# A recurrent attention's added states kept with the head outside, and written with a step

## The chip, the cores and the metric

The kernel runs on the 8 cores of one Trainium2 chip. Each core takes 16 of the 128 batches (512 tokens of 128 values) through the whole network and writes its own part of the output; the cores exchange nothing. The metric is the device time in microseconds of the slowest core, as the median over several executions. A core has a matmul engine (TensorE, in the profile PE, its weight loads PEld), a vector engine (VectorE, DVE), an activation engine (ScalarE, ACT), GpSimd (POOL) and SyncE (SP). All data are fp32.

## The reference, cut to what matters

Two blocks follow one another, each a residual attention and a residual mixture of experts behind a modulation by a condition vector. The change lies in the second block's attention, a recurrence over 32 steps with 16 heads of 8 values:

```python
def step(carry, inp):
    h_kk, h_kv = carry
    qt, kt, vt, ft, bt = inp
    fexp = jnp.exp(ft)[..., None, None]
    bkt = bt[..., None] * kt
    h_kk = fexp * h_kk + jnp.einsum('bhi,bhj->bhij', bkt, kt)
    h_kv = fexp * h_kv + jnp.einsum('bhi,bhj->bhij', bkt, vt)
    A = h_kk + diag_lamb
    qs = cg_solve(A, qt, CG_ITERS)
    ot = jnp.einsum('bhi,bhij->bhj', qs, h_kv)
    return ((h_kk, h_kv), ot)
```

What a step adds to the two 8x8 states of a head is an outer product of `bkt` with `vt` and with `kt`: 8 x 16 = 128 values a head and token. The state after a step is a sum of all earlier additions, each weighted by the product of the forget factors since. Behind the recurrence come a gate, a normalization, a projection, and the second block's experts.

## The kernel before, in words

A core's 512 tokens are four tiles of 128 (4 batches of 32 steps each); two tiles make a chunk, and there are two chunks, `c` = 0 and 1. The first block's attention runs first. Then the phase called mixing runs all the rest; each engine's order of work is a list written out by hand, so an instruction that waits holds everything listed behind it on its engine. The experts are 68 numbered units (two matmul pairs, a SiLU, a product, a down projection) woven between.

The recurrence is done without a loop over time. Per tile `n` of a chunk:

- `m_span` (line 1923, VectorE) makes a scan of the forget factors, 128x512; `m_blocks` (ScalarE, four copies with a scale, one instruction for each batch) spreads it into `blocks`, for each head a 128x128 matrix from tokens to tokens with the four batches on the diagonal.
- `m_added` (line 1905, VectorE) makes the additions, the outer product of `bk` (beta times the key) with `kv` (value and key), 128 partitions x 2048 elements, in `U_`. There are two of them a chunk, four in all. `bk` and `kv` lie with the head innermost (16 heads in a row).
- `m_states` (line 1131, TensorE) multiplies, head by head, `blocks` of the head (stationary) by the head's 128 values of `U_` (moving) and so gets all states after all steps. Chunk 0 does this in eight pieces of 4 heads, chunk 1 in four pieces of 8, each chunk in two places in PSUM in turn: a piece waits until ScalarE has copied out the piece before last (`m_keep`, written through the helper on line 1314), and the first piece of a tile waits for `m_blocks` and `m_added` of the tile. A matmul call on fp32 operands stands in the profile as two instructions, so a piece is 8 instructions in chunk 0 and 16 in chunk 1.
- `m_diagonal` (line 1935, VectorE) waits for the chunk's last copy and adds lambda; an elimination of the 8x8 systems follows (lines 1941, 1947, 1969, 1977), a back substitution (2006, 2012, 2018) and the products of the solution with the states (line 2032, two halves), all on VectorE; `m_summed` (line 1143, TensorE) sums those products over i in 16 instructions, and the gate (line 2039), the normalization and the projections follow.

Around chunk 0's states, the list of VectorE is: span, added for tile 0; span, added for tile 1; maximum (1823), subtraction (1827), sum (1832), reciprocal, probabilities and four weighted products (1844) of chunk 1's other attention, `k`; the query; then the diagonal and elimination of chunk 0, woven with the small steps of chunk 1. ScalarE's list there is: blocks of tiles 0 and 1, copies of pieces 0 and 1, the exponential of the `k` attention of chunk 1 (with a load of its table), copies 2 to 7. TensorE's is: the eight pieces of chunk 0, then the transposed sums of the weighted products (line 1069, `prod` stationary, the identity moving), projections, forget factors (line 1108), the pieces 0 to 2 of chunk 1, `m_summed` of chunk 0, piece 3 of chunk 1, and the projection of chunk 0.

Around chunk 1's states, VectorE's list is: the end of the elimination of chunk 0, added for tile 0, span of tile 1, right side, first back step, added for tile 1, back substitution with the query of chunk 1 between, the two products of line 2032, and the gate.

Of the kernel before, what the change touches and what calls it, by code (L numbers as in the profile page):

```python
# [23 lines left out]
P = 128  # L24
# [580 lines left out]
NC = 2  # L605
# [3 lines left out]
H1, D1 = 16, 8  # L609
# [39 lines left out]
ADDED = D1 * 2 * D1  # L649
# [57 lines left out]
def mixing_phase(nc, ctx, dram, ps, w, loaded, loaded_early, late, arena, x1, attention, out):  # L707
# [13 lines left out]
    def each(place, shape):  # L721
        return [place(shape) for _ in range(CHUNKS)]
# [54 lines left out]
    bk = each(arena, [P, D1, SYS])  # L777
    gT = each(arena, [D1, CH])
    gate = each(arena, [P, CH])
    U_ = arena([P, NC, ADDED, H1])  # L780
    fm = arena([P, NC, H1, N])
    query = each(arena, [P, D1, SYS])
    room = each(arena, [P, max(t * (D1 - k) + (D1 - 1 - k - t) * (D1 - k - t) for k, t in enumerate(TOP_ROWS)), SYS])
# [1 line left out]
    blocks = w13[:].rearrange("p e t h -> p (e t h)")[:, 0:NC * H1 * P].rearrange("p (u h b n) -> p u h b n", u=NC, h=H1, b=GB)  # L785
# [101 lines left out]
    def pieces(c, piece):  # L887

        heads = PIECE_HEADS[c]
        n, first = piece * heads // H1, piece * heads % H1  # L890
        return n, first, heads, STATES[c][piece % 2]

    def last_piece(c, n):
        return (n + 1) * H1 // PIECE_HEADS[c] - 1
# [4 lines left out]
    def split_n(ap):  # L899
        return ap.rearrange("p j (n h) -> p j n h", n=NC)  # L900
# [16 lines left out]
    def tensor(pe):  # L917
# [193 lines left out]
        def m_states(c, piece):  # L1111

            n, first, heads, state = pieces(c, piece)
            if first == 0:
                pe.wait_ge(*m_act[c].done(f"db{n}"))
                pe.wait_ge(*m_dve[c].done(f"U{n}"))
            if piece >= 2:

                pe.wait_ge(*m_act[c].done(f"kept{piece - 2}"))
            elif c == 0:  # L1120

                pe.wait_ge(*(g_dve[c].done("span0") if piece else m_act[c].done("q")))
            elif piece == 0:

                pe.wait_ge(*m_act[c].done("k"))
            else:

                pe.wait_ge(*m_act[c].done("v"))
                pe.wait_ge(*g_dve[c].done("span0"))
            for h in range(heads):  # L1130
                last = nc.tensor.matmul(state[:, h, :], blocks[:, n, first + h].rearrange("p b n -> p (b n)"), U_[:, n, :, first + h],  # L1131
                                        start=True, stop=True)
            last.then_inc(m_pe[c](f"st{piece}"), 1)

# [88 lines left out]
        def then():  # L1223
# [30 lines left out]
            m_gate(0)  # L1254
            m_forgets(0, 1)
            m_states(0, 0)
            m_states(0, 1)
            m_states(0, 2)
            m_states(0, 3)
            m_states(0, 4)  # L1260
# [393 lines left out]
    def vector(dve):  # L1654
        tt, ts, stt, red = nc.vector.tensor_tensor, nc.vector.tensor_scalar, nc.vector.scalar_tensor_tensor, nc.vector.tensor_reduce
# [242 lines left out]
        def m_added(c, n):  # L1898

            dve.wait_ge(*m_dve[c].done("bk"))  # L1900
            dve.wait_ge(*m_act[c].done("v"))
            if c:
                dve.wait_ge(*m_pe[c - 1].done(f"st{last_piece(c - 1, n)}"))
            terms = [P, D1, 2 * D1, H1]
            tt(U_[:, n].rearrange("p (i j) h -> p i j h", i=D1), split_n(bk[c])[:, :, n, :].unsqueeze(2).broadcast_to(terms),  # L1905
               split_n(kv[c])[:, :, n, :].unsqueeze(1).broadcast_to(terms), ALU.mult).then_inc(m_dve[c](f"U{n}"), 1)

        def m_query(c):
# [223 lines left out]
        def then():  # L2132
# [54 lines left out]
            m_beta_key(0)  # L2187
            m_span(0, 0)
            m_added(0, 0)
            m_span(0, 1)  # L2190
            m_added(0, 1)
            k_max(1)
            k_sub(1)
# [55 lines left out]
            next(first, None)  # L2249
            next(first, None)  # L2250
            m_added(1, 0)
            m_span(1, 1)
            m_rhs(0)
# [205 lines left out]
def block_pair(nc, dram, out):  # L2459

    with ExitStack() as ctx:
# [15 lines left out]

        ends, attention = attention_phase(nc, ctx, dram, ps, x1, Arena(shared), load_rest)
        mixing = mixing_phase(nc, ctx, dram, ps, w, loaded, loaded_early, late, Arena(shared), x1, ends, out)
        block = ctx.enter_context(nc.Block())  # L2480

# [48 lines left out]
```

## Time and profile before

| | |
|---|---|
| time, median of 3 runs | 314.18 us (313.12 to 327.41) |
| profiled execution, time | 312.83 us |
| profiled execution, span of the slowest core | 311.3 us (8 cores: 307.1 to 311.3) |
| TensorE busy | 262.2 us, 84% |
| VectorE busy | 200.5 us, 64% |
| ScalarE busy | 124.9 us, 40% |
| GpSimd busy | 56.7 us, 18% |

The busy share is an average over stages. What counts is which engine or wait ends last in the stage that is changed. TensorE's granted clock has two levels, 2.4 GHz (1.00) and 1.2 GHz (0.50).

### The profile page before, as it was taken

How to read it: one execution, taken by the hardware profiler on the slowest of the kernel's cores; microseconds unless marked ns; L12 is line 12 of the kernel's file. 1: busy time of each engine (PE TensorE's matmuls, PEld its weight loads, DVE VectorE, ACT ScalarE, POOL GpSimd, SP SyncE). 2: the span in 40 equal slices, each digit the busy share in tenths (PEclk: the TensorE clock that was granted, in tenths of full speed). 3: DMA queues.
4: the chain of work that ended last, by engine and by line, in shares of the span. 5: the costliest groups of instructions: out<-in, count | busy, mean ns of one | idle time of the engine just before them, and what ended most of it. 6: DMA issues, size and time to landing. Idle time of an engine off the chain costs nothing.

```text
span 311.3 us, 5636 instructions; the slowest of 8 cores (307.1 to 311.3 us)
## 1 busy us (share of the span) xinstructions
PE 262.2 (84%) x1745; PEld 215.2 (69%) x1745; DVE 200.5 (64%) x437; ACT 124.9 (40%) x266; POOL 56.7 (18%) x66
## 2 busy tenths in 40 slices
PE   5988679898899999998984997658964897899994
PEld 5844345657688978997972997318953786678893
DVE  1429669896774534658378689999577987502431
ACT  2001323434664565676045830335222342314743
POOL 4103332314021131114220000300001022102122
PEclk9999989999999999999999899956997799958999
DMA  6999910000000002100000000000000000000000
GB/s 162 303 340 313 332 66 2 2 2 2 2 1 2 0 3 40 26 0 0 2 1 1 2 0 2 0 1 0 2 0 1 0 0 4 0 0 19 0 1 20
DMA packets 7242, 12.89 MB, mean 41 GB/s; under 512 B 4023, under 2 KB 6173, under 8 KB 6445
## 3 DMA queue, kind: packets, MB, share of 16 engines
q1 hardware_dynamic: 7213, 12.53, 13.3%
q8 instruction: 15, 0.25, 0.3%
q14 instruction: 14, 0.11, 0.1%
HBM read 12.02 MB, written 0.51 MB: 40 GB/s over the span
## 4 chain that ended last, share of the span: by engine, by line
PE 50%; DVE 25%; issue 14%; ACT 5%; POOL 2%; DVEq 1%; DMA 1%; ACTq 0%; POOLq 0%
PE ps L1131 8%; PE ps L957 7%; PE ps L941 6%; PE ps L942 6%; DVE shared L548 3%; PE ps L258 3%; DVE shared L473 3%; DVE shared L467 3%; PE ps L218 2%; PE ps L1143 2%; PE ps L1069 2%; ACT shared L1314 2%; PE ps L975 1%; PE ps L326 1%; PE ps L1060 1%
## 5 line engine op out<-in xcount | busy, mean ns | idle before, releaser
L1661 DVE TENSOR_TENSOR p_hid<-p_sil,ps 128x256 f32<-128x256 f32 x68 | 27.9, 417 | 33.9 <-ACT p_sil L1314 33.1
L1314 ACT ACTIVATE p_sil<-ps 128x256 f32<-128x256 f32 x68 | 25.4, 384 | 38.5 <-PE ps L942 34.5
L1131 PE MATMUL ps<-shared,w_w 128*128 128x128 f32 x128 | 28.8, 398 | 7.6 <-DVE shared L1905 4.2
L1131 PEld LDWEIGHTS ps<-shared,w_w 128*128 128x128 f32 x128 | 26.6, 231 | 11.2 <-issue 10.1
L258 PE MATMUL ps<-shared 128*128 128x512 f32 x48 | 26.4, 685 | 2.1 <-ACT shared L399 1.3
L957 PEld LDWEIGHTS ps<-w_w,p_hid 128*128 128x128 f32 x144 | 21.0, 191 | 4.9 <-issue 3.3
L1314 ACT ACTIVATE p_scaled<-ps,p_cw 128x128 f32<-128x128 f32 x68 | 21.1, 366 | 6.7 <-PE ps L957 2.4
L957 PE MATMUL ps<-w_w,p_hid 128*128 128x128 f32 x144 | 21.9, 277 | 1.4 <-DVE p_hid L1661 1.4
L1314 ACT ACTIVATE shared<-ps 128x256 f32<-128x256 f32 (+4 forms) x28 | 12.3, 479 | 25.7 <-PE ps L975 9.1
L957 PEld LDWEIGHTS ps<-w_w_dn,p_hid 128*128 128x128 f32 x128 | 19.0, 195 | 4.8 <-issue 3.4
L941 PE MATMUL ps<-p_yT,w_w 128*128 128x256 f32 x72 | 21.9, 385 | 0.0
L957 PE MATMUL ps<-w_w_dn,p_hid 128*128 128x128 f32 x128 | 20.0, 282 | 2.0 <-DVE p_hid L1661 1.9
L942 PE MATMUL ps<-p_yT,w_w 128*128 128x256 f32 x72 | 21.4, 379 | 0.0
L941 PE MATMUL ps<-p_xnT,w_w_up 128*128 128x256 f32 x64 | 21.0, 411 | 0.0
L1595 POOL TENSOR_TENSOR p_res<-p_res,p_scaled 128x256 f32<-128x256 f32 x16 | 11.9, 746 | 48.6 <-ACT p_scaled L1314 48.5
L942 PE MATMUL ps<-p_xnT,w_w_up 128*128 128x256 f32 x64 | 20.3, 401 | 0.0
L1595 POOL TENSOR_TENSOR p_acc<-p_acc,p_scaled 128x256 f32<-128x256 f32 x16 | 13.8, 862 | 32.7 <-ACT p_scaled L1314 32.5
L1314 ACT ACT_TABLE_LOAD x13 | 16.7, 1283 | 3.5 <-PE ps L942 3.3
L258 PEld LDWEIGHTS ps<-shared 128*128 128x128 f32 x48 | 9.6, 219 | 11.3 <-issue 11.1
L942 PEld LDWEIGHTS ps<-p_yT,w_w 128*128 128x128 f32 x72 | 13.7, 190 | 1.8
L1069 PE MATMUL ps<-w_ident,shared 128*128 128x128 f32 x128 | 14.8, 275 | 0.0
L1069 PEld LDWEIGHTS ps<-w_ident,shared 128*128 128x128 f32 x128 | 14.6, 192 | 0.0
(234 smaller groups left out, 495.3 us busy)
## 6 DMA issues: line engine op xcount, KB each, us to landing
w_w<-w SPq DMA_DIRECT2D x1, 2304.0 KB
w_w_up<-w_up SPq DMA_DIRECT2D x1, 2048.0 KB
shared<-w_qkv SPq DMA_DIRECT2D x1, 1536.0 KB, 8.6
late<-early_rows SPq DMA_DIRECT2D x1, 1183.0 KB, 11.3
w_w<-w SPq DMA_DIRECT2D x1, 1152.0 KB
w_w_dn<-w_dn SPq DMA_DIRECT2D x1, 1024.0 KB
shared<-w_out SPq DMA_DIRECT2D x1, 512.0 KB, 10.5
w_own_heads<-own_heads SPq DMA_DIRECT2D x1, 256.0 KB
```

The lines of the kernel that those rows point to most:

```text
L258: last = nc.tensor.matmul(bank[:, j * 512:(j + 1) * 512], xnT[:, tile, :], w_qkv[:, part * INNER + j * 512:part * INNER + (j + 1) * 512], ...
L467: nc.vector.tensor_tensor(rc[:, i, :].rearrange("p (h f) -> p h f", f=HD), psum.rearrange("p (h f) -> p h f", f=HD), cos[:].unsqueeze(1).b ...
L473: nc.vector.tensor_tensor(rs[:, i, :].rearrange("p (h f) -> p h f", f=HD)[:, :, out], psum.rearrange("p (h f) -> p h f", f=HD)[:, :, other ...
L548: last = nc.vector.transpose(pbd[rows, :, rows], pr[rows, :, :])
L941: nc.tensor.matmul(bank[:, 0:CH], wa, x_in, start=True, stop=True)
L942: nc.tensor.matmul(bank[:, CH:2 * CH], wb, x_in, start=True, stop=True).then_inc(up, 1)
L957: last = nc.tensor.matmul(tile_(DOWN_BANKS[u // 2 % 2], n), tile_(hid[:, u % RING, :], n), weights, start=(which == 0 and n == 0), stop=(w ...
L1069: last = nc.tensor.matmul(tile_(M_BANK[c][0], n), prod[:, (n * H1 + o) * D:(n * H1 + o + 1) * D], ident[:], start=(o == 0), stop=(o == H1 ...
L1131: last = nc.tensor.matmul(state[:, h, :], blocks[:, n, first + h].rearrange("p b n -> p (b n)"), U_[:, n, :, first + h], start=True, stop= ...
L1314: return nc.scalar.activation(out_, in_, func, **kw)
L1595: tt(total, before, scaled[:, at % 2, :], ALU.add).then_inc(acc, 1)
L1661: tt(hid[:, u % RING, :], sil[:, u % RING, :], UP_BANK[u % RING][:, CH:2 * CH], ALU.mult).then_inc(mul, 1)
```

## The change

`U_` is laid out as tile, head, value instead of tile, value, head. The outer product computes the same elements in the same order (value outside, head inside), so its reads stay as they were; its writes, which were one contiguous run of 2048 elements, now step 128 elements (512 bytes) from one to the next, 16 times, and then start one element further. The matmul's moving operand, 128 elements with a step of 16 (64 bytes) before, is now 128 elements in a row. The number of instructions, their order, their waits and the size of `U_` stay.

```diff
--- before.py
+++ after.py
@@ -777,7 +777,7 @@
     bk = each(arena, [P, D1, SYS])
     gT = each(arena, [D1, CH])
     gate = each(arena, [P, CH])
-    U_ = arena([P, NC, ADDED, H1])
+    U_ = arena([P, NC, H1, ADDED])
     fm = arena([P, NC, H1, N])
     query = each(arena, [P, D1, SYS])
     room = each(arena, [P, max(t * (D1 - k) + (D1 - 1 - k - t) * (D1 - k - t) for k, t in enumerate(TOP_ROWS)), SYS])
@@ -1128,7 +1128,7 @@
                 pe.wait_ge(*m_act[c].done("v"))
                 pe.wait_ge(*g_dve[c].done("span0"))
             for h in range(heads):
-                last = nc.tensor.matmul(state[:, h, :], blocks[:, n, first + h].rearrange("p b n -> p (b n)"), U_[:, n, :, first + h],
+                last = nc.tensor.matmul(state[:, h, :], blocks[:, n, first + h].rearrange("p b n -> p (b n)"), U_[:, n, first + h, :],
                                         start=True, stop=True)
             last.then_inc(m_pe[c](f"st{piece}"), 1)
 
@@ -1902,7 +1902,7 @@
             if c:
                 dve.wait_ge(*m_pe[c - 1].done(f"st{last_piece(c - 1, n)}"))
             terms = [P, D1, 2 * D1, H1]
-            tt(U_[:, n].rearrange("p (i j) h -> p i j h", i=D1), split_n(bk[c])[:, :, n, :].unsqueeze(2).broadcast_to(terms),
+            tt(U_[:, n].rearrange("p h (i j) -> p i j h", i=D1), split_n(bk[c])[:, :, n, :].unsqueeze(2).broadcast_to(terms),
                split_n(kv[c])[:, :, n, :].unsqueeze(1).broadcast_to(terms), ALU.mult).then_inc(m_dve[c](f"U{n}"), 1)
 
         def m_query(c):
```

## Rows read from the trace of the kernel before

**Rows 1.** The page's list of groups: instructions, then busy us, mean ns of one, idle before.
```profile
L1131 PE MATMUL ps<-shared,w_w 128*128 128x128 f32 x128 | 28.8, 398 | 7.6 <-DVE shared L1905 4.2
...
L1069 PE MATMUL ps<-w_ident,shared 128*128 128x128 f32 x128 | 14.8, 275 | 0.0
```

**Rows 2.** The timeline of 164 to 194 us: start, us, engine, what, count, idle before.
```profile
164.01 1.12 PE L1108 MATMUL ps<-shared,w_same_batch 128*128 128x512 f32 x2
...
167.42 2.27 DVE L1905 TENSOR_TENSOR shared<-shared 128x2048 f32<-128x2048 f32 x1
...
170.84 14.34 PE L1131 MATMUL ps<-shared,w_w 128*128 128x128 f32 x64 [3.35 <-ACT w_w L1314]
...
174.13 0.69 DVE L1827 TENSOR_TENSOR shared<-shared 128x512 f32<-128x512 f32 x1
174.81 0.60 ACT L1314 ACTIVATE late<-ps 128x512 f32<-128x512 f32 x1 [0.80 <-PE ps L1131]
175.42 1.28 ACT L1314 ACT_TABLE_LOAD   x1
...
177.45 1.07 DVE L1832 TENSOR_REDUCE shared<-shared 128x32 f32<-128x512 f32 x1 [2.62 <-ACT shared L1314]
...
182.49 2.35 DVE L1844 TENSOR_TENSOR shared<-shared 128x1024 f32<-128x1024 f32 x2
...
185.00 7.32 PE L1069 MATMUL ps<-w_ident,shared 128*128 128x128 f32 x64
185.33 0.60 ACT L1314 ACTIVATE late<-ps 128x512 f32<-128x512 f32 x1 [1.15 <-PE ps L1131]
186.03 0.43 DVE L1935 TENSOR_TENSOR late<-late,p_lam 128x256 f32<-128x256 f32 x1 [1.19 <-ACT late L1314]
```

**Rows 3.** Windows: busy us and instructions touched by engine, then TensorE's granted clock.
```profile
170.00:171.00 1.00, 0.16 (x1) 0.19 (x2) 1.00 (x2) 0.52 (x2) 0.00 (x0) 0.75 0.00 0
172.00:173.00 1.00, 1.00 (x7) 1.00 (x6) 1.00 (x2) 1.00 (x3) 0.00 (x0) 0.50 0.00 0
174.00:175.00 1.00, 1.00 (x6) 0.95 (x6) 0.72 (x2) 0.20 (x2) 0.00 (x0) 1.00 0.00 0
204.00:206.00 2.00, 1.38 (x4) 0.50 (x2) 1.87 (x10) 0.38 (x1) 0.00 (x0) 0.50 0.00 0
```

**Rows 4.** The timeline again, 205 to 240 us.
```profile
204.84 2.05 PE L1108 MATMUL ps<-shared,w_same_batch 128*128 128x512 f32 x2 [0.62 <-ACT shared L1314]
...
211.10 10.79 PE L1131 MATMUL ps<-shared,w_w 128*128 128x128 f32 x48 [4.22 <-DVE shared L1905]
...
212.72 2.28 DVE L1905 TENSOR_TENSOR shared<-shared 128x2048 f32<-128x2048 f32 x1
...
220.10 2.36 DVE L2032 TENSOR_TENSOR late<-late 128x1024 f32<-128x1024 f32 x2
...
221.72 3.63 PE L1143 MATMUL ps<-late,w_ident 128*128 128x256 f32 x16
...
225.53 0.42 DVE L2039 SCALAR_TENSOR_TENSOR shared<-shared,ps 128x256 f32<-128x256 f32 x1 [3.07 <-PE ps L1143]
```

**Rows 5.** Groups of ScalarE by shape, the whole span.
```profile
L1314 ACT ACTIVATE late<-ps 128x512 f32<-128x512 f32 x8 | 4.7, 592 | 5.9 <-PE ps L1131 5.9
...
L1314 ACT ACTIVATE p_demod_tok<-ps 128x512 f32<-128x512 f32 x1 | 0.6, 597 | 1.4 <-PE ps L1006 1.4
```

**Rows 6.** Groups of VectorE by shape, the whole span.
```profile
L1905 DVE TENSOR_TENSOR shared<-shared 128x2048 f32<-128x2048 f32 x4 | 9.1, 2268 | 0.0
...
L1823 DVE TENSOR_REDUCE shared<-shared 128x32 f32<-128x512 f32 x2 | 2.2, 1076 | 0.0
...
L1871 DVE TENSOR_REDUCE shared<-shared 128x64 f32<-128x512 f32 x2 | 1.4, 678 | 0.0
...
L2045 DVE TENSOR_REDUCE shared<-shared 128x32 f32<-128x256 f32 x2 | 1.2, 586 | 0.9 <-ACT shared L1314 0.9
...
L2071 DVE TENSOR_REDUCE p_ms<-shared 128x2 f32<-128x256 f32 x2 | 0.8, 420 | 8.9 <-ACT shared L1314 7.3 <-ACT p_res L1314 1.6
```

## The prediction, made before the changed kernel was run

> **What bounds the kernel now.** I read the page first: TensorE is the busiest engine, VectorE the next, and in the list of groups the dearest of TensorE is the one this change touches, line 1131, 128 instructions in 28.8 us [rows 1]. A matmul of fp32 operands shows as two instructions, so these are 64 calls. The same number of instructions of the same 128x128 shape on line 1069 takes 14.8 us [rows 1]. The timeline says how fast each stream runs: 64 instructions of line 1131 in 14.34 us (224 ns each), directly behind them 64 of line 1069 in 7.32 us (114 ns each) [rows 2]. Both have contiguous stationary operands; the moving operand of line 1131 steps 64 bytes from element to element, that of line 1069 none. The windows show that this is not the array's clock: as many instructions of line 1131 touch a microsecond at a granted clock of 0.50 (7 in 172 to 173) as at 1.00 (6 in 174 to 175) [rows 3], and ScalarE's copy behind each piece of eight is held to a beat of 1.75 us, 219 ns an instruction (its last stands 1.15 us idle for it [rows 2]). So the stream waits for its strided reads: 219 ns / 128 = 1.71 ns an element.
>
> That group lies on the chain of waits in two places, chunk 0 (170.84 to 185.19 us) and chunk 1 (211.10 to 221.89 us). But the other engine stands right behind it. In chunk 0 VectorE's own work ends at 184.84 us and it waits only 1.19 us for ScalarE's last copy of the states (line 1935) and 2.62 us for an exponential (line 1832) [rows 2]. In chunk 1 it has no wait until 222.46 us [rows 4]. And VectorE makes the operand, in four outer products of 2.27 us (line 1905), none of them with idle time around it. So the gain on TensorE must be read against a few tenths to one microsecond of slack, and a dearer outer product counts whole, four times.
>
> **Removed: the stride of the moving operand.** 128 instructions go from about 219 to about 112 ns at the full clock, 13.7 us of TensorE time. At the half clock a contiguous one takes about twice that (two 512-column instructions of line 1108 take 1.12 us from 164.01 on and 2.05 us from 204.84 on, where the clock is 0.50 [rows 2 to 4]), some 213 to 224 ns, so there nothing is gained. Each block starts at the half clock and stays there for about 3 us (0.50 in 172 to 173, 1.00 in 174 to 175 [rows 3]): its first 14 or so instructions keep their pace.
>
> Chunk 0: what paces the pieces then is ScalarE, whose order is copy 0, copy 1, table load, exponential, copies 2 to 7, two banks in turn. Copies take 0.60 us, a piece of eight instructions 0.9 us; with copy 2 behind the exponential, four rounds of about 0.95 us bring the last copy to some 4.8 us behind the exponential's end, near 182 us with the old outer product, earlier than VectorE's 184.84. So of 14 us only the slack comes back: the 1.19 us wait less the 0.15 us that a hand-over costs, 1.04, and about 0.4 us because the table load (175.42) no longer waits for copy 1 but for the subtraction that ends at 174.82 [rows 2]. **Gain 1.4 us.**
>
> Chunk 1: three pieces (48 instructions) run ahead of the sum over i (line 1143). That sum needs the first output product of VectorE, which ends at 221.28 (line 2032 starts at 220.10, two in 2.36 us [rows 4]). Now it starts behind the third piece, 221.8 to 221.9; then behind VectorE at 221.43. **Gain 0.35 us.** Together 1.75 us on the path. The fourth piece (sixteen instructions, 3.5 us at 219 ns) lies beside VectorE's small chain and is worth nothing; its cover is the normalization, until 230 us.
>
> **Added: the write with a step of 512 bytes.** The reads of line 1905 keep runs of 16; its writes become single elements. The trace has no such write on VectorE. Lower bound: ScalarE writes the states in hopping runs of 4 at the price of a contiguous copy (592 ns for 512 elements against 597) [rows 5]: surcharge 0, x = 0 for each product. A gain of time I exclude: 2268 ns for 2048 elements [rows 6] is already one element each 1.04 ns plus 0.14. Nearest rows: VectorE's reductions that read single elements. With a 128-byte step 512 elements take 1076 ns against 678 contiguous, 0.78 ns each; with 64 bytes 256 take 586 against 420, 0.65 ns each [rows 6]; TensorE's 64-byte read gives 1.71 ns an element, 0.67 over 1.04. These are reads, yet three ports at nearly one number. I take 0.70 ns: x = 2048 x 0.70 = **1.43 us, a product of 3.70 us**. Upper bound: 64 to 128 bytes added 0.13 ns; two more doublings to 512 give 1.04 ns, x = 2.13 us.
>
> The Trainium skill, "Vector Engine (DVE) Microarchitecture Reference", section "Measured stream behaviour on trn2", states that a port runs at full rate only for runs of at least two adjacent words, and lists 1.71 ns an element for a destination that hops 4 KiB every element. That speaks against this change; the reductions [rows 6] agree for reads, and no row here shows a write. By its 1.71, an estimate, x would be 1.34 us and the sum 0.35 us lower than mine. The same table has 2.50 ns for a destination stepping 24 words; by that, an estimate, x would be near 3 us and the time near 326. Rival (b) is that case, priced from rows.
>
> Where x lands: chunk 0 has two products ahead of the subtraction, and exponential, reduction and weighting follow it in order: 2x - 1.4 at line 1935. From there VectorE is full up to the second block, so chunk 1 starts that much late and adds 2x more. At line 1143 the shift is 4x - 1.75 = 5.72 - 1.75 = **+3.97 us**. Behind it stands a single chain: VectorE waits 3.07 us for that sum (line 2039) [rows 4], and normalization, projection and the last experts follow it. I carry the shift to the end.
>
> **The clock.** The third piece now ends about 2 us after the second product of chunk 1; VectorE then needs 6.3 us (215.0 to 221.28) to the output product. TensorE, dense there today, will stand idle about 4.4 us. Ahead of the first block it stood 3.35 us without work and the clock fell in 170 to 171; it was back at 1.00 by 174, some 3.1 us of dense work later [rows 2, 3]. If the sum over i starts like that, it does in 3.1 us what it did in 1.55: **+1.5 us**, bounds 0 (no fall) and 3.6 (all sixteen instructions, 3.63 us today [rows 4], at half clock).
>
> **The sum.** +3.97 + 1.5 = +5.5 us. The profiled execution took 312.83 us (span 311.3), 1.35 under the median of 314.18; the same shift on the median gives **319.6 us**, +1.7%. About 2% (6.3 us) is what a measurement of this kernel tells from no change, and I count the chances by it.
>
> **Rivals.**
> (a) The clock holds through the sum over i: for it, that the third piece may end later than I lay it and leave a shorter gap; against it, the shorter gap ahead of the first block, behind which it fell. +3.97: 318.2 us. Chance 0.20.
> (b) The 512-byte write is dearer than the reads, x = 2.13: 8.5 - 1.75 + 1.5 = +8.3, 322.5 us. For it, 128 bytes costs more than 64; against it, TensorE's number. With the clock's fall 4x - 1.75 + 1.5 reaches the 2% of 6.3 us at x = 1.63, a product of 3.9 us. Chance 0.15.
> (c) The other side, not slower: writes are not waited for and x = 0, as ScalarE's hopping copies suggest (though their runs are of 4 at least). Then -1.75, and with a fall of the clock (the gap would be 3.4 us) about -0.5: 312.4 to 313.7 us. It decides below x = 0.44 without the fall. Faster by 2% it cannot be, since VectorE's slack is all there is. Chance 0.10.
> (d) The change doesn't speed the matmuls, because something other than the moving read holds them at 219 ns. Then the pieces of chunk 0 queue behind the late exponential and end 2.3 us late, the sum over i starts about 4.7 us late without a gap ahead of it: 318.9 us. The contiguous stream of line 1069 right behind speaks against it. Chance 0.05.
> The forecast has 0.50. Of its half, 0.16 lies beyond 2% (x over 1.63, or a longer low clock). So slower 0.32; faster 0.02, a remainder of (c) for slack that I don't see; same 0.66. The range of 315.5 to 323.0 holds (a), (b), (d) and the forecast with surcharges from 0.6 to 1.04 ns, reaches down for the spread of the median, and leaves out (c).
>
> **What would show it.** Line 1905 at 3.6 to 3.8 us (2.27: rival c; above 3.9: b). Line 1131 at a spacing near 112 ns when the clock is 1.00 and twice that at 0.50. Line 1935 without a wait for ScalarE, and TensorE idle between the states and line 1069. Line 1143 starting 0.15 us behind line 2032, after a gap of over 4 us, and longer than 3.63 us at a clock under 1.00. The forecast is wrong if the first number is off by over 0.2 us, or if VectorE finds slack that I read as none between 186 and 222 us.

## The result, and the profile after

The changed kernel takes 317.9 us as the median of 4 runs (317.06 to 319.0). Its ratio to the kernel before is 1.0142, with an interval of 1.0087 to 1.0198. A repeat on another occasion gives 317.69 us and 1.0140 (1.0108 to 1.0173), beside 312.92 us for before. So the change costs about 4.5 us, 1.4%. The profiled execution took 319.0 us, its span 317.4 us (cores 310.5 to 317.4).

The page's list of groups, columns as in [rows 1]:

```profile
L1131 PE MATMUL ps<-shared,w_w 128*128 128x128 f32 x128 | 21.2, 342 | 13.9 <-DVE shared L1905 10.8
...
L1905 DVE TENSOR_TENSOR shared<-shared 128x2048 f32<-128x2048 f32 x4 | 14.8, 3696 | 0.0
```

TensorE's group fell from 28.8 to 21.2 us [rows 1], and its idle time grew from 7.6 to 13.9 us. The outer products rose from 9.1 to 14.8 us [rows 6] and still never wait. So 7.6 us were taken from an engine that then stands idle for most of them, and 5.7 us were put on the one that it then waits for.

The timeline of the slowest core, 7, answers to [rows 2] and [rows 4] (start, us, engine, what, count, idle before):

```profile
167.30 3.67 DVE L1905 TENSOR_TENSOR shared<-shared 128x2048 f32<-128x2048 f32 x1
...
171.22 3.54 PE L1131 MATMUL ps<-shared,w_w 128*128 128x128 f32 x16 [3.84 <-DVE shared L1905]
...
177.41 1.28 ACT L1314 ACT_TABLE_LOAD   x1 [1.72 <-DVE shared L1827]
...
179.96 5.44 PE L1131 MATMUL ps<-shared,w_w 128*128 128x128 f32 x32 [2.58 <-ACT late L1314]
...
184.45 2.35 DVE L1844 TENSOR_TENSOR shared<-shared 128x1024 f32<-128x1024 f32 x2
185.24 7.31 PE L1069 MATMUL ps<-w_ident,shared 128*128 128x128 f32 x64
...
186.72 0.42 DVE L1935 TENSOR_TENSOR late<-late,p_lam 128x256 f32<-128x256 f32 x1
...
213.46 8.13 PE L1131 MATMUL ps<-shared,w_w 128*128 128x128 f32 x48 [7.04 <-DVE shared L1905]
...
214.99 3.75 DVE L1905 TENSOR_TENSOR shared<-shared 128x2048 f32<-128x2048 f32 x1
...
223.75 2.36 DVE L2032 TENSOR_TENSOR late<-late 128x1024 f32<-128x1024 f32 x2
225.13 5.38 PE L1143 MATMUL ps<-late,w_ident 128*128 128x256 f32 x16 [3.53 <-DVE late L2032]
230.68 0.42 DVE L2039 SCALAR_TENSOR_TENSOR shared<-shared,ps 128x256 f32<-128x256 f32 x1 [4.57 <-PE ps L1143]
...
236.83 1.19 PE L1167 MATMUL ps<-shared,w_wo 128*128 128x256 f32 x2 [0.74 <-ACT shared L1314]
```

Three things are to be seen. Line 1935 waits no more for ScalarE (1.19 us before [rows 2]). TensorE stands idle 3.53 us ahead of the sum over i, where there was no gap [rows 4]. And that sum, untouched by the change, takes 5.38 us instead of 3.63, so that VectorE waits 4.57 us for it instead of 3.07. The windows say why (columns as in [rows 3]):

```profile
223.00:225.00 2.00, 0.00 (x0) 0.00 (x0) 1.69 (x5) 0.00 (x0) 0.00 (x0) 1.00 0.00 0
225.00:226.00 1.00, 0.87 (x3) 0.82 (x4) 1.00 (x1) 0.00 (x0) 0.00 (x0) 0.80 0.00 0
226.00:228.00 2.00, 2.00 (x6) 1.56 (x5) 0.11 (x1) 0.00 (x0) 0.00 (x0) 0.50 0.03 8
229.00:230.00 1.00, 1.00 (x6) 0.85 (x5) 0.00 (x0) 0.00 (x0) 0.00 (x0) 0.99 0.00 0
238.00:240.00 2.00, 2.00 (x22) 1.72 (x21) 1.90 (x4) 0.42 (x2) 0.00 (x0) 0.50 0.00 0
```

TensorE did nothing in 223 to 225; the clock went to its lower level as the sum began, stood at 0.50 in 226 to 228, was back at 0.99 in 229 to 230, and fell once more for the projection (0.50 in 238 to 240).

The table follows all kernels through the same instants, as medians over the eight cores of one profiled execution each, in us from the start of the first outer product, whose own duration is the first column. For the changed kernel they are those of the execution above; its mean core and ratio are from the repeat. "Mean core" is the span of a core averaged over all cores and runs, where, as in the ratios, runs in which one die ran longer at a lower clock are left out. It is the finest measure here, since the metric takes the slowest of eight cores; its standard error is 0.1 to 0.4 us. The kernels were measured on three occasions, and the 309.50 of before is the average over all three, which by themselves gave 309.30 (again, the two halves, pairs), 309.83 (the two chunks, pairs_kept_busy, pairs_fourth_first) and 309.35 (the rest). So differences of mean core carry half a microsecond of doubt. The profiled execution of before has a mean core of 308.5 us, 1.0 under its average, so that shifts at line 2071, which rest on that one execution, may be too large.

| kernel | outer product | 1935 starts | sum over i starts | it takes | gate 2039 | line 2071 | mean core | ratio (95%) |
|---|---|---|---|---|---|---|---|---|
| before | 2.27 | 18.59 | 54.29 | 3.63 | 58.10 | 69.66 | 309.50 | 1 |
| changed | 3.68 | 19.42 | 57.74 | 5.38 | 63.44 | 75.72 | 314.45 | 1.0140 (1.0108 to 1.0173) |
| matmul_alone | 2.26 | 17.26 | 52.74 | 5.38 | 58.27 | 70.74 | 309.34 | 0.9995 (0.9972 to 1.0018) |
| write_alone | 3.68 | 20.83 | 59.05 | 3.69 | 62.92 | 74.94 | 314.25 | 1.0123 (1.0086 to 1.0160) |
| pairs | 2.27 | 17.25 | 52.72 | 5.38 | 58.24 | 69.70 | 309.40 | 1.0008 (0.9982 to 1.0034) |
| chunk0_only | 3.68 | 19.42 | 55.48 | 3.63 | 59.29 | 71.87 | 310.39 | 1.0034 (1.0014 to 1.0055) |
| chunk1_only | 2.27, 3.7 | 18.60 | 56.78 | 5.38 | 62.33 | 74.76 | 313.62 | 1.0171 (1.0139 to 1.0204) |
| pairs_kept_busy | 2.27 | 17.22 | 53.37 | 3.61 | 57.16 | 67.53 | 307.35 | 0.9911 (0.9886 to 0.9936) |
| pairs_fourth_first | 2.27 | 17.15 | 52.87 | 3.69 | 56.74 | 69.30 | 308.46 | 0.9936 (0.9913 to 0.9960) |
| changed_kept_busy | 3.68 | 19.43 | 57.77 | 3.69 | 61.64 | 71.93 | 311.74 | 1.0074 (1.0050 to 1.0098) |
| stepped_reads | 3.69 | 19.62 | 57.99 | 5.85 | 64.17 | 76.30 | 314.25 | 1.0144 (1.0118 to 1.0171) |
| runs_of_four | 2.27 | 19.11 | 55.22 | 3.63 | 59.03 | 71.49 | 310.65 | 1.0100 (1.0070 to 1.0129) |
| pairs_busier | 2.27 | 17.21 | 53.36 | 3.61 | 57.15 | 67.55 | 308.66 | 0.9948 (0.9926 to 0.9970) |

### The profile page after: what moved, and what is told of

It reads as the page before. It is cut to its first block, busy times and chain, and to the rows that moved or that the text cites. A ratio compares the mean times of both kernels' runs of the same rounds, so it can differ in the third digit from the quotient of the medians.

```text
span 317.4 us, 5636 instructions; the slowest of 8 cores (310.5 to 317.4 us)
## 1 busy us (share of the span) xinstructions
PE 259.1 (82%) x1745; PEld 212.9 (67%) x1745; DVE 205.8 (65%) x437; ACT 125.0 (39%) x266; POOL 56.8 (18%) x66
## 4 chain that ended last, share of the span: by engine, by line
PE 46%; DVE 27%; issue 17%; ACT 5%; POOL 2%; DVEq 1%; DMA 1%; ACTq 0%; POOLq 0%
PE ps L941 7%; PE ps L957 7%; PE ps L942 7%; PE ps L258 3%; DVE shared L548 3%; PE ps L1143 3%; PE ps L218 2%; DVE shared L473 2%; PE ps L1069 2%; DVE shared L467 2%; ACT shared L1314 2%; PE ps L975 2%; PE ps L326 1%; PE ps L1060 1%; DVE shared L1905 1%
## 5 line engine op out<-in xcount | busy, mean ns | idle before, releaser
L1131 PE MATMUL ps<-shared,w_w 128*128 128x128 f32 x128 | 21.2, 342 | 13.9 <-DVE shared L1905 10.8
L1131 PEld LDWEIGHTS ps<-shared,w_w 128*128 128x128 f32 x128 | 20.6, 255 | 15.9 <-issue 15.9
L957 PEld LDWEIGHTS ps<-w_w_dn,p_hid 128*128 128x128 f32 x128 | 19.8, 204 | 4.2 <-issue 2.7
L957 PE MATMUL ps<-w_w_dn,p_hid 128*128 128x128 f32 x128 | 20.7, 290 | 1.3 <-DVE p_hid L1661 1.0
L941 PE MATMUL ps<-p_xnT,w_w_up 128*128 128x256 f32 x64 | 21.4, 420 | 0.0
L942 PE MATMUL ps<-p_xnT,w_w_up 128*128 128x256 f32 x64 | 20.7, 408 | 0.0
L1905 DVE TENSOR_TENSOR shared<-shared 128x2048 f32<-128x2048 f32 x4 | 14.8, 3696 | 0.0
L1069 PE MATMUL ps<-w_ident,shared 128*128 128x128 f32 x128 | 14.8, 275 | 0.0
```

What stands on the lines that cost most here:

```text
L941: nc.tensor.matmul(bank[:, 0:CH], wa, x_in, start=True, stop=True)
L942: nc.tensor.matmul(bank[:, CH:2 * CH], wb, x_in, start=True, stop=True).then_inc(up, 1)
L957: last = nc.tensor.matmul(tile_(DOWN_BANKS[u // 2 % 2], n), tile_(hid[:, u % RING, :], n), weights, start=(which == 0 and n == 0), stop=(w ...
L1069: last = nc.tensor.matmul(tile_(M_BANK[c][0], n), prod[:, (n * H1 + o) * D:(n * H1 + o + 1) * D], ident[:], start=(o == 0), stop=(o == H1 ...
L1905: tt(U_[:, n].rearrange("p h (i j) -> p i j h", i=D1), split_n(bk[c])[:, :, n, :].unsqueeze(2).broadcast_to(terms), split_n(kv[c])[:, :, n ...
```

## The experiments

My theory behind the prediction: the two halves of the change act apart, and the lost time is four dearer products less TensorE's slack, plus a clock that falls in the gap ahead of the sum over i. Its rivals: the matmuls' gain is worth more than the slack; the step is dear on the write only; the clock's fall costs nothing that comes through.

### again

The changed kernel, unaltered, against before once more.

> The changed kernel once more, to narrow its ratio. Theory V (the step's price lies whole on VectorE's list: four products 1.43 us dearer, less 1.75 us of slack returned by the faster matmuls, plus about 1.5 us of a lower clock in the sum over i): +5.5 us, ratio 1.017. Theory C (what is lost is TensorE's clock, VectorE's dearer products being hidden by the shorter matmul stream): between +1 and +3 us, 1.003 to 1.010.

317.69 us, 1.0140 (1.0108 to 1.0173). The slowdown is real and below 2%. The interval holds theory V's 1.017, near its end, and lies above theory C's 1.010. In its trace the sum over i lasts 5.31 to 6.54 us on the eight cores, so no core escapes the fall.

### matmul_alone and write_alone: one half of the change each

matmul_alone keeps the old contiguous write into the new layout (the values then stand permuted, and the states are those of permuted values), so only the matmul's read changes:

```diff
-            tt(U_[:, n].rearrange("p h (i j) -> p i j h", i=D1), ...
+            tt(U_[:, n].rearrange("p h v -> p (h v)").rearrange("p (i j h) -> p i j h", i=D1, h=H1), ...
```

write_alone keeps the stepped write and lets the matmul read with the old step of 64 bytes (again permuted values):

```diff
-                last = nc.tensor.matmul(..., U_[:, n, first + h, :],
+                last = nc.tensor.matmul(..., U_[:, n].rearrange("p h v -> p (h v)").rearrange("p (v h) -> p v h", h=H1)[:, :, first + h],
```

> The tile lies with the head outside and the matmul reads 128 values in a row, but the outer product writes the tile in one contiguous run, so the states are computed from permuted values: only the time is meant. Theory V: products 2.27 us, line 1131 near 110 ns an instruction, only the slack returns, -1.75 us, of which the lower clock in the sum over i may take back up to 1.5: -0.2 to -1.75 us, ratio 0.994 to 0.999. Theory C: the same fall of the clock with no price on VectorE, so +1 us or more, over 1.003. If TensorE's stream were what bounds these stages as the chain of waits has it: -8 us or more, 0.975.

> The outer product writes with the 512-byte step, but the matmul reads with its old step of 64 bytes, so the states are computed from permuted values: only the time is meant. Theory V: products 3.70 us; TensorE's stream stays at 14 us and 10.8 us and is pushed behind the late exponential, +2.3 us at the diagonal of chunk 0 and +4.7 us at the sum over i, no gap and no lower clock there: +4.7 us, ratio 1.015, thus about the same as with both. Theory C: without the shorter matmul stream nothing hides VectorE, and nothing falls: +5.7 us or more.

matmul_alone: line 1935 comes 1.33 us earlier and the sum over i starts 1.55 us earlier, as the slack allows, and the time doesn't move: 0.9995. Its timeline, core 1:

```profile
219.26 5.38 PE L1143 MATMUL ps<-late,w_ident 128*128 128x256 f32 x16 [2.83 <-DVE late L2032]
...
224.81 0.42 DVE L2039 SCALAR_TENSOR_TENSOR shared<-shared,ps 128x256 f32<-128x256 f32 x1 [4.56 <-PE ps L1143]
```

and core 0 of the same execution:

```profile
220.57 3.69 PE L1143 MATMUL ps<-late,w_ident 128*128 128x256 f32 x16 [2.10 <-DVE late L2032]
```

The shorter matmuls leave a gap. Where it was 2.83 us the clock fell and the sum took 1.75 us more, which is all that was gained; on core 0 it was 2.10 us and the sum kept its 3.69. Six cores lost the clock (gaps of 2.57 to 2.98 us) and two kept it. The gate then stands at +0.17 us, line 2071 at +1.08, of which the mean core shows nothing (309.34 us).

write_alone, timeline of core 1:

```profile
179.19 7.20 PE L1131 MATMUL ps<-shared,w_w 128*128 128x128 f32 x32 [0.87 <-ACT late L1314]
...
187.24 0.43 DVE L1935 TENSOR_TENSOR late<-late,p_lam 128x256 f32<-128x256 f32 x1 [1.19 <-ACT late L1314]
...
213.73 10.79 PE L1131 MATMUL ps<-shared,w_w 128*128 128x128 f32 x48 [5.62 <-DVE shared L1905]
...
225.47 3.69 PE L1143 MATMUL ps<-late,w_ident 128*128 128x256 f32 x16 [0.95 <-DVE late L2032]
```

The matmuls keep the pace of before (48 in 10.79 us, as in [rows 4]), line 1935 waits 1.19 us again, and both instants are late by what rival (d) had laid out: +2.24 and +4.76 against 2.3 and 4.7. With TensorE working until shortly before the sum, the clock holds. The cost in mean core, 4.75 us, is nearly that of the whole change (4.95): the gain of the matmul half is worth 1.3 us at the sum's start, and the fall takes it back (the gate stands at 63.44 with it and at 62.92 without).

### pairs: both ports with cheap access

Two heads lie side by side, so the write goes in runs of two elements (8 bytes) and the matmul reads with a step of two:

```diff
+    U_ = arena([P, NC, H1 // 2, ADDED, 2])
...
+                last = nc.tensor.matmul(..., U_[:, n, (first + h) // 2, :, (first + h) % 2],
...
+            tt(U_[:, n].rearrange("p g (i j) t -> p i j g t", i=D1), ...
```

> The tile lies as pairs of heads outside, then the 128 values, then the two heads: the outer product writes runs of two adjacent words, the matmul reads with a step of 8 bytes; results stay right. If the price is one of single-element hops on either port: products 2.3 us, matmuls at 110 ns, time as with the matmul's part alone, -0.2 to -1.75 us, ratio 0.994 to 0.999. If any step above one word costs TensorE its rate: matmuls stay at 219 ns and the ratio at 1.000. If any hop costs VectorE: products near 3 us or more and the ratio over 1.005.

Both sides are free. The product takes 2.27 us, and TensorE's group on the page is even below that of the changed kernel:

```profile
L1131 PE MATMUL ps<-shared,w_w 128*128 128x128 f32 x128 | 19.9, 323 | 8.7 <-DVE shared L1905 4.6
```

Yet the time is that of before, 1.0008 (0.9982 to 1.0034), with the instants of matmul_alone up to the gate. So even a layout that is cheap on both sides gives nothing here. On five cores, with gaps of 2.41 to 2.85 us, the gain of 1.6 us at the sum's start is lost in the sum itself. On the other three, with 1.97 to 2.23 us, the sum kept its 3.69 us and the gate came 1.2 to 1.5 us earlier than before; but on all eight the projection then took 1.19 us, against 0.67 on four cores before, and line 2071 came only 0.2 to 0.7 us earlier on those three.

### chunk0_only and chunk1_only

The changed layout for one chunk, the old access for the other, in both lines (write shown):

```diff
+            tt(U_[:, n].rearrange("p h (i j) -> p i j h", i=D1) if c == 0 else U_[:, n].rearrange("p h v -> p (h v)").rearrange("p (i j h) -> p i j h", i=D1, h=H1), ...
```

> Only chunk 0's tile lies with the head outside and is written with the step; chunk 1 keeps the old layout. Theory V (price on VectorE's list): line 1935 +0.8 us as in the changed kernel, chunk 1 starts 0.8 to 1.0 us late and its sum over i keeps its pace and its 3.7 us; mean span of a core +1 us, ratio 1.003. If the two chunks' prices do not add (slack between them): +0, 1.000.

> Only chunk 1's tile lies with the head outside and is written with the step; chunk 0 keeps the old layout. Theory V: two products of 3.70 us, the sum over i starts 2 x 1.43 - 0.3 = +2.5 us late behind VectorE, after a gap, and takes 5.4 us instead of 3.7: +4.3 us at line 2039, mean span of a core +4 us, ratio 1.013. Theory C (only the clock): about +1.8 us.

Chunk 0 costs 0.9 us of mean core and leaves the sum its clock (3.63 us); its projection, though, takes 1.19 us on seven of eight cores. Chunk 1 costs 4.1 us with the fall. Together 5.0, which is the whole (4.95); against before on their own occasion alone they are 0.6 and 3.8, and the whole is 5.15, so the parts add up to within 0.8 us. Chunk 1, core 2:

```profile
222.15 5.38 PE L1143 MATMUL ps<-late,w_ident 128*128 128x256 f32 x16 [3.19 <-DVE late L2032]
...
227.71 0.42 DVE L2039 SCALAR_TENSOR_TENSOR shared<-shared,ps 128x256 f32<-128x256 f32 x1 [4.57 <-PE ps L1143]
```

One number doesn't fit a sum of parts: chunk1_only's ratio, 1.0171, is above the whole change's 1.0140, while its mean core is 0.8 us below. The two intervals overlap, and the ratio follows the slowest core, which is picked by two things that have little to do with the change. The first outer product starts up to 3.4 us apart on the cores of one execution. And from line 2071 to a core's end the changed kernel's profiled execution takes 70.7 to 70.8, 72.0 to 72.1, 74.3 to 74.5 or 76.1 us, and before's 70.8 to 74.3. Up to chunk 1's gate, 29.1 us behind line 2071, its cores agree to 0.03 us, and they part around chunk 1's projection. Core 2, which needs 70.7 us:

```profile
274.92 0.41 PE L980 MATMUL ps<-w_ident,shared 128*128 128x128 f32 x2 [1.39 <-DVE shared L2065]
...
276.07 0.67 PE L1167 MATMUL ps<-shared,w_wo 128*128 128x256 f32 x2 [0.73 <-ACT shared L1314]
```

and core 1, which needs 74.3 us:

```profile
277.32 0.53 PE L980 MATMUL ps<-w_ident,shared 128*128 128x128 f32 x2 [1.42 <-DVE shared L2065]
...
278.58 1.19 PE L1167 MATMUL ps<-shared,w_wo 128*128 128x256 f32 x2 [0.73 <-ACT shared L1314]
```

The same work after nearly the same wait, once at the higher and once at the lower clock; on others the fall comes some instructions later. The profiled execution of chunk1_only has no longer last stretch than that of the changed kernel (73.1 us on average in both), so with five runs behind its ratio the difference may be chance.

### pairs_kept_busy and changed_kept_busy: fill the gap

If the fall of the clock is what takes the gain back, work in the gap must give it free again. On the list of TensorE, the third piece of chunk 1 is multiplied once more ahead of the sum over i (16 instructions) and twice behind the fourth piece (32), into a bank that has been copied out:

```diff
+        def again(times):
+
+            n, first, heads, state = pieces(1, 2)
+            pe.wait_ge(*m_act[1].done("kept2"))
+            for _ in range(times):
+                for h in range(heads):
+                    nc.tensor.matmul(state[:, h, :], ...)
...
             m_states(1, 2)
+            again(1)
             m_summed(0)
             m_states(1, 3)
+            again(2)
```

> The layout in pairs of heads, with matmuls of chunk 1's third piece repeated (same results into the same place, no signal): once in the gap ahead of the sum over i, twice behind the fourth piece. It adds 48 instructions of work to TensorE. If the clock is what takes the matmuls' gain back: the sum over i takes 3.7 us, the projection behind it runs at full clock, and the mean core is 1.5 to 3 us faster than before, ratio 0.990 to 0.995. If the gain was never there: the added work costs nothing or something, 1.000 to 1.005.

> The changed kernel with the same repeated matmuls as in the kept-busy kernel of pairs (48 instructions, same results into the same place): once ahead of the sum over i, twice behind the fourth piece. If the changed kernel's loss is 3.5 us of dearer products and the rest is the clock: the sum over i takes 3.7 us, line 2039 comes 3.5 to 3.8 us later than before instead of 5.3, mean core +2.5 to +3.5 us instead of +5, ratio 1.007 to 1.010. If the clock has no part in it: +5 us, 1.014.

pairs_kept_busy, core 0 (line numbers 9 to 11 higher):

```profile
217.43 2.05 PE L1141 MATMUL ps<-shared,w_w 128*128 128x128 f32 x16 [1.27 <-ACT shared L1325]
219.32 3.61 PE L1152 MATMUL ps<-late,w_ident 128*128 128x256 f32 x16
...
224.58 3.79 PE L1141 MATMUL ps<-shared,w_w 128*128 128x128 f32 x32
...
229.32 0.67 PE L1176 MATMUL ps<-shared,w_wo 128*128 128x256 f32 x2 [0.73 <-ACT shared L1325]
```

The sum follows directly and takes 3.61 us; the projection takes 0.67 us, where the changed kernel has 1.19 on all cores and before has it on three of eight and 0.67 on four. It is the fastest kernel of the study: 310.76 us, 0.9911 (0.9886 to 0.9936), 2.05 us of mean core below pairs (2.6 when each is held against before on its own occasion), with 48 matmul instructions of useless work. It starts the sum 0.65 us later than pairs, since the filling runs a little too long, and still wins. Its lead over before is 0.94 us at the gate and 2.13 at line 2071, so over half of it arises behind the sum, where the filling holds the clock for the projection. What the same filling would give before's own layout was not measured.

changed_kept_busy, core 4:

```profile
221.41 2.02 PE L1141 MATMUL ps<-shared,w_w 128*128 128x128 f32 x16 [1.26 <-ACT shared L1325]
...
224.25 3.69 PE L1152 MATMUL ps<-late,w_ident 128*128 128x256 f32 x16 [0.83 <-DVE late L2043]
...
228.12 0.42 DVE L2050 SCALAR_TENSOR_TENSOR shared<-shared,ps 128x256 f32<-128x256 f32 x1 [2.88 <-PE ps L1152]
```

The gap is 0.83 us, the clock holds, VectorE waits 2.88 us. The mean core falls from +4.95 to +2.24 us against before: 2.7 us of the changed kernel's time sit behind the clock, of which 1.8 us show at the gate. The rest comes with the projection, which on three cores of before is slow too. What the dearer products cost is seen between the two kept-busy kernels, which both run the sum and the projection at the full clock: 311.74 - 307.35 = 4.4 us, as at the start of the sum (57.77 - 53.37), or 4.9 by their own occasions.

### pairs_fourth_first: fill the gap with work that is needed

The fourth piece of chunk 1 stands ahead of the sum over i on TensorE's list, in the pairs layout:

```diff
-            m_summed(0)
             m_states(1, 3)
+            m_summed(0)
```

> The layout in pairs of heads, with the fourth piece of chunk 1 listed ahead of the sum over i: it fills 1.8 us of the gap there with useful work. Clock theory: the sum takes 3.7 us instead of 5.4, line 2039 about 1.5 us earlier than before, but behind the sum TensorE stands idle longer and the projection runs at the low clock: mean core -0.5 to -1.5 us, ratio 0.995 to 0.999. If it is not the idle gap that takes the clock down: 5.4 us for the sum and 1.000.

0.9936 (0.9913 to 0.9960). The timeline, core 0:

```profile
220.22 3.69 PE L1143 MATMUL ps<-late,w_ident 128*128 128x256 f32 x16 [0.22 <-DVE late L2032]
...
229.03 0.54 PE L980 MATMUL ps<-w_ident,shared 128*128 128x128 f32 x2 [5.12 <-DVE shared L2065]
230.30 1.19 PE L1167 MATMUL ps<-shared,w_wo 128*128 128x256 f32 x2 [0.74 <-ACT shared L1314]
```

The sum is saved, but the piece is missing behind it: the next gap is 5.12 us and the projection runs at the lower clock. The gate comes 1.36 us earlier than before, line 2071 only 0.36. The ratio is better than the 0.995 to 0.999 that was expected.

### stepped_reads: the step on the read side

The outer product goes head by head, so its write is one run and both inputs step from element to element or repeat:

```diff
+            by_head = [P, H1, D1, 2 * D1]
+            tt(U_[:, n].rearrange("p h (i j) -> p h i j", i=D1), split_n(bk[c])[:, :, n, :].rearrange("p i h -> p h i").unsqueeze(3).broadcast_to(by_head),
+               split_n(kv[c])[:, :, n, :].rearrange("p j h -> p h j").unsqueeze(2).broadcast_to(by_head), ALU.mult)...
```

> The same tile, head outside, but the outer product runs with the head outside too: it writes one contiguous run and takes its second input with a step of 128 bytes at each element and the first as one element eight times sixteen. If a single-element hop costs a read port what it costs the write port: products 3.6 to 3.9 us, ratio near the changed kernel's 1.014. If reads are cheaper than the write: under 3.3 us and a ratio under 1.010.

The page's group:

```profile
L1906 DVE TENSOR_TENSOR shared<-shared 128x2048 f32<-128x2048 f32 x4 | 14.9, 3715 | 0.0
```

3715 ns beside 3696: the same price with one input that steps 128 bytes at each element (the other repeats its own 16 times), so the surcharge is not one of writes, and turning the loops round does not avoid it. 1.0144 (1.0118 to 1.0171).

### runs_of_four

As pairs, with four heads side by side (a read step of 16 bytes for the matmul, write runs of 16 bytes):

```diff
+    U_ = arena([P, NC, H1 // 4, ADDED, 4])
```

> Groups of four heads outside, then the 128 values, then the four heads: the product writes runs of four words, the matmul reads with a step of 16 bytes. If TensorE needs two of its elements in 16 bytes: line 1131 back at 219 ns an instruction and the ratio at 1.000 with the old kernel's instants; if its limit lies above 16 bytes: 110 ns and the instants of the pairs.

The page's group, and the timeline of core 0:

```profile
L1131 PE MATMUL ps<-shared,w_w 128*128 128x128 f32 x128 | 29.8, 407 | 8.8 <-DVE shared L1905 5.4
```

```profile
170.77 14.83 PE L1131 MATMUL ps<-shared,w_w 128*128 128x128 f32 x64 [3.35 <-ACT w_w L1314]
...
211.54 11.21 PE L1131 MATMUL ps<-shared,w_w 128*128 128x128 f32 x48 [6.23 <-DVE shared L1905]
```

The product stays at 2.27 us. But the matmuls are slower still than with 64 bytes (28.8 us and 398 ns in [rows 1]): a step of 16 bytes costs the whole price and a little more, one of 8 bytes nothing. The ratio of 1.000 that was expected was missed: at 1.0100 (1.0070 to 1.0129) it is slower than before. The sum starts 0.93 us late, and the matmuls account for it: 0.49 us more in chunk 0 (14.34 in [rows 2]) and 0.42 more in the three pieces of chunk 1 (10.79 in [rows 4]).

### pairs_busier

pairs_kept_busy with 24 more repeated instructions in the gap that follows chunk 0's projections (the second argument adds 4 calls):

```diff
             s_z(0)
+            again(1, 4)
             s_znT(0)
```

> The kept-busy kernel of pairs with 24 more repeated instructions in the gap of 3.4 us behind the projection of chunk 0, after which TensorE ran eight 256-column matmuls at the low clock. If these are on the path: another 1 to 3 us, ratio 0.982 to 0.988; if VectorE's elimination sets the pace there, no more than 0.5 us, 0.990.

0.9948 (0.9926 to 0.9970), slower than pairs_kept_busy by 1.3 us of mean core (1.8 by their own occasions), though equal up to line 2071. Neither expectation allowed for that. Core 0:

```profile
232.84 2.99 PE L1141 MATMUL ps<-shared,w_w 128*128 128x128 f32 x24
...
240.13 0.59 PE L942 MATMUL ps<-p_xnT,w_w_up 128*128 128x256 f32 x2
243.99 1.19 PE L957 MATMUL ps<-w_w_dn,p_hid 128*128 128x128 f32 x4 [3.27 <-DVE p_hid L1673]
244.98 1.06 PE L941 MATMUL ps<-p_xnT,w_w_up 128*128 128x256 f32 x2
```

The first three units now run at the full clock (0.59 us a pair of instructions where the lower clock takes 1.06), are done early, and wait 3.27 us for VectorE, whose list at that point is the elimination of chunk 1. In that gap the clock falls after all, for work that pairs_kept_busy does at the full clock (its line 957 starts at 244.06 and takes 0.68 us), and the sum of chunk 1 comes 1.4 to 2.9 us later behind line 2071 than there. Filling a gap helps only where what follows is on the path.

## Why the prediction was right and where it was wrong

The sign, the two opposed halves and the fall of the clock came as laid out. The step that failed is the one from the forecast to its chances, a bound of 2% under which nothing would be measured: +1.4% was measured clear of no change. Of the terms of the sum, the shift at line 1935 was too large (+0.83 us, not +1.46), the fall was too cheap (1.75, not 1.5), and a second fall at the projection was left out.

**The product.** x = 1.43 us, 3.70 us a product: measured 3.696 us, no idle time around it. Rival (c), writes for nothing, fell; so did (b), 2.13 us. The choice among far ends by three reading ports held for a writing one, and stepped_reads shows why: read or write, one element at a time costs the same. That it hit to a hundredth of a microsecond is luck, since its rows, 0.65 and 0.78 ns, allow 1.33 to 1.60 us. The Trainium skill, "Vector Engine (DVE) Microarchitecture Reference", section "Measured stream behaviour on trn2", gives 1.71 ns an element for a destination that hops 4 KiB every element. With the fixed 0.14 us of the prediction the trace has (3696 - 140)/2048 = 1.74 ns for a hop of 512 bytes, so it agrees within 2%. The 2.50 ns of its row for steps of 24 words did not come for this step. That runs of two adjacent words go at full rate is shown by pairs.

**The matmuls.** Rival (d) fell. At the full clock 16 instructions take 2.02 us and 32 take 3.74 to 3.79 (kept-busy timelines), so 16 more cost 1.7 us, some 110 ns each. At the half clock nothing is gained, as laid out: 16 in 3.54 us, 221 ns each.

**The slack.** 1.4 us in chunk 0 and 1.75 in all; alone, the matmul half brought line 1935 1.33 us and the sum 1.55 us earlier. Two signs in chunk 0 were misread without cost. The last copy was to come 4.8 us behind the exponential; in the trace it ends 6.8 us behind it, because the clock falls within the chunk, after TensorE's new idle time between pieces (2.58 us): 32 instructions take 5.44 us, with a granted clock of 1.00 in 177 to 180 and 0.50 in 182 to 184. And TensorE was to stand idle between the states and line 1069; it goes straight over. VectorE's own late work hides both.

**The shift at line 1935** was to be 2x - 1.4 = +1.46 us and is +0.83. This is a term of wrong size. The parts can be read off the timeline: line 1935 starts as 1844 ends, with no hand-over, so that 1.27 us of its wait come back instead of 1.04; the two products move the maximum (line 1823) by 2.72 us instead of 2.86; the maximum itself took 1.01 instead of 1.11 us; and the table load starts 0.07 us behind the subtraction (177.33), not 0.2. These make up 0.60 of the 0.63 us. With 2x more and 0.35 less for chunk 1 the sum over i should start at +3.97 and starts at +3.45.

**The clock.** The fall came on all eight cores, and rival (a) fell with it. It costs 1.75 us in the sum on the median core, up to 2.9, against 1.5. The gap ahead of it was forecast at 4.4 us and over 4, and is 3.4 to 4.1 us: the third piece ended 2.9 us behind the second product on core 7, not 2. The gate stands at +5.34 us, almost the forecast's +5.5, by luck: the start was 0.5 us better and the fall dearer. What I left out is that the clock falls again for the projection: 0.7 us more by line 2071 (+6.06). My sentence "I carry the shift to the end" took no account of it.

**The end.** Of +6.06 us, +4.95 stand in the mean core and +4.5 to +4.8 in the time. The profiled executions alone differ by more, 6.2 us; that of before ran about 1 us under its average over 57 runs, and that of the changed kernel 0.4 us over its own. Together these two offsets are more than the 1.1 us that the mean core lacks, so no recovery behind line 2071 needs to be assumed; none was measured either way.

**The time.** 319.6 us was forecast and 317.7 to 317.9 measured. About 1.1 us of the miss is the base: I added the 1.35 us between the profiled execution and a median of three runs, and 57 further runs of before have their median at 313.1 us. The rest is the shift, +4.6 instead of +5.5. The range of 315.5 to 323.0 held it.

**The chances.** Here the prediction failed. I wrote that "about 2% (6.3 us) is what a measurement of this kernel tells from no change", and gave no measurable change 0.66 with a forecast of +1.7%. The measured interval, 1.0087 to 1.0198, lies wholly above 1, and the repeat's, 1.0108 to 1.0173, more clearly still. The sign and the main terms were right; the bound of what can be seen was too coarse by a factor of over three (the interval reaches 0.55% to either side), and with all cases but (c) at +1.3% or more, 0.9 belonged on slower.

## What to carry to other kernels

Compare the two ports before moving a stride from one to the other: here the matmul's stride was mostly hidden behind VectorE, while each strided element on VectorE was on the path; a layout in pairs of words costs neither side. Where a change makes TensorE faster ahead of something it must wait for, look at what it does next: a gap can drop the clock for the very work that ends the chain, and moving needed work into that gap (0.6%), or repeating some there and in the next one (0.9%), was worth more than the layout alone (nothing measurable). And state how fine the measurement is from the runs at hand, not from a round number.

## What the runs showed of the hardware that I had not expected

- A matmul's moving operand of fp32 with a step of 8 bytes is as fast as a contiguous one (19.9 us for the 128 instructions in pairs, 20.0 in matmul_alone); with 16 bytes it is as slow as with 64, or a little slower (29.8 us in runs_of_four, 28.8 and 29.1 before and in write_alone).
- VectorE pays 0.70 ns more an element for single-element hops, whether they are in an input (3715 ns) or the output (3696 ns), and nothing for runs of two or four (2269 ns).
- The same gap does not always bring the same clock: 1.39 us ahead of the last projection on a core that kept it, 1.42 us on one that lost it, and 1.42 us as well on core 6, which kept it and needs 70.8 us. From there on the cores of one execution part by up to 5.4 us.
